# Experts that follow the scan at 52 steps instead of 56, with the chain between them in fewer steps

**Profiler page.** One profiled execution on the slowest core, in us unless ns is written; L12 is line 12 of the kernel. 1 busy time (PEld: TensorE's weight loads), 2 busy tenths in 40 slices (PEclk: granted clock), 3 DMA queues, 4 the chain that ended last, 5 costly groups with the idle time before them and its releaser, 6 DMA issues. The chain is left out here.

```text
span 3398.4 us, 39583 instructions
## 1 busy us (share of the span) xinstructions
PE 3024.2 (89%) x11504; PEld 1714.5 (50%) x11504; DVE 2660.1 (78%) x3528; ACT 2296.8 (68%) x3491; POOL 2356.1 (69%) x1680
## 2 busy tenths in 40 slices
PE   3589999999999999998889999988977799999997
PEld 1156676666676667775334433443422344444442
DVE  5989999999999997554799999999996544555543
ACT  2467676767677666664666677677653588888886
POOL 3578898888888887773587888797784244444443
PEclk7589999999999999999899999999999899999999
DMA  2034444444444444552122222222221122222222
GB/s 96 13 94 133 124 131 130 132 124 124 134 123 129 128 121 132 149 148 85 60 69 69 74 72 66 75 71 69 69 74 60 60 99 99 105 104 105 105 105 90
DMA packets 199619, 335.40 MB, mean 99 GB/s; under 512 B 21379, under 2 KB 57380, under 8 KB 199020
## 3 DMA queue, kind: packets, MB, share of 16 engines
q1 hardware_dynamic: 199404, 332.86, 32.6%
HBM read 325.69 MB, written 7.09 MB: 98 GB/s over the span
## 5 line engine op out<-in xcount | busy, mean ns | idle before, releaser
L1447 POOL TENSOR_TENSOR c_hc<-c_h,c_c_rep 128x1024 f32<-128x1024 f32 x256 | 602.9, 2359 | 196.4 <-DVE c_h L1498 139.3
L1983 POOL TENSOR_TENSOR d_acc<-d_acc,d_prod 128x512 f32<-128x512 f32 x240 | 319.9, 1344 | 450.5 <-DVE d_prod L2051 449.4
L1498 DVE TENSOR_TENSOR_SCAN c_h<-c_decay,c_carry,c_v_ps 128x512 f32<-128x512 f32 x512 | 629.7, 1266 | 0.0
L1940 ACT ACTIVATE d_hmid<-d_up,d_b 128x1024 f32<-128x1024 f32 x512 | 530.7, 1119 | 73.0 <-PE d_up L1835 72.9
L1344 ACT ACTIVATE c_decay<-c_dt,c_a_cols 128x512 f32<-128x512 f32 x512 | 359.4, 719 | 303.9 <-DVE c_h L1498 287.3
L1190 PE MATMUL c_y_ps<-c_hc,ident 128*128 128x512 f32 x1024 | 500.4, 612 | 67.6 <-POOL c_hc L1447 57.3
L708 POOL TENSOR_TENSOR ab_inner_low<-ab_inner,ab_inner_high 128x512 fp32r<-128x512 f32 x264 | 341.1, 1292 | 212.4 <-ACT ab_inner_high L575 210.5
L564 ACT ACTIVATE ab_gate_ps<-ab_gate_ps,ab_raw_d 128x512 f32<-128x512 f32 x264 | 174.4, 661 | 416.3 <-PE ab_gate_ps L409 416.3
L2051 DVE SCALAR_TENSOR_TENSOR d_prod<-d_ring,d_b,d_w_rep 128x512 f32<-128x512 f32 x240 | 180.2, 751 | 267.9 <-PE d_ring L1845 182.4
L690 POOL TENSOR_TENSOR ab_hc<-ab_h,ab_c_rep 128x512 f32<-128x512 f32 x256 | 331.0, 1293 | 72.6 <-DVE ab_h L771 64.4
L696 POOL TENSOR_TENSOR ab_gu_low<-ab_raw_gu,ab_gu_high 128x512 fp32r<-128x512 f32 x264 | 341.2, 1292 | 4.4 <-ACT ab_gu_high L551 4.4
(11 more groups left out here) (240 smaller groups left out, 6544.4 us busy)
## 6 DMA issues: line engine op xcount, KB each, us to landing
ab_raw_gu<-in_b_experts SPq DMA_DIRECT2D x264, 256.0 KB, 3.5
ab_w_rep<-ab_w_scratch SPq DMA_DIRECT2D x264, 256.0 KB, 3.7
c_c_rep<-c_c_scratch SPq DMA_DIRECT2D x256, 256.0 KB, 3.2
d_w_rep<-d_w_scratch SPq DMA_DIRECT2D x256, 256.0 KB
ab_raw_d<-in_b_experts SPq DMA_DIRECT2D x264, 129.0 KB, 2.1
ab_raw_x<-in_xT SPq DMA_DIRECT2D x32, 256.0 KB, 4.9
out<-xT SPq DMA_DIRECT2D x8, 512.0 KB, 10.6
xT<-in_xT SPq DMA_DIRECT2D x1, 3072.0 KB, 12.6
```

Source lines behind the costliest of these rows:

```text
L1447: nc.gpsimd.tensor_tensor(hc[:, q % HC], h[:, q % HR], c_rep[:, q % BC].unsqueeze(1).broadcast_to([P, PAIR, CH]), ALU.mult).then_inc(hc_re ...
L1498: nc.vector.tensor_tensor_scan(out=h[:, q % HR, m, :], data0=decay[:, i % DEC, :], data1=v_ps[m][:], initial=carry[:, i:i + 1], op0=ALU.mu ...
L1940: nc.scalar.activation(hmid[:, (2 * q + r) % HM], up_ps[(2 * q + r + c * 2 * NU) % UP][:], ACT.Gelu, bias=b1[:, e:e + 1]).then_inc(gelu_re ...
L1983: nc.gpsimd.tensor_tensor(acc[:, s, g, :], acc[:, s, g, :], prod[:, q % PR, :], ALU.add).then_inc(add_ready, 1)
```

**Timings so far.**

| | us |
|---|---|
| median of 3 runs | 3405.55 |
| lowest, highest | 3405.06, 3408.46 |
| profiled execution, its time | 3400.28 |
| its span | 3398.4 |

**Task.**

```python
# first layer, scan
A_bar = jnp.exp(A[None, None] * Delta[..., None])
B_bar = 1.0 / A * (A_bar - 1.0) * Bm[..., None, :]
def step(state, xs):
    Ab, Bb, x, c = xs
    state = state * Ab + x[..., None] * Bb
    return (state, jnp.einsum('bdn,bn->bd', state, c))
x = _layernorm(x + scan(x))
# first layer, experts
aff = jax.nn.sigmoid(jnp.dot(x, Wr) + br)
top_v, top_i = jax.lax.top_k(aff, 8)
top_w = top_v / (jnp.sum(top_v, axis=-1, keepdims=True) + 1e-09)   # into w_full, 0 elsewhere
shared = jnp.dot(silu(jnp.dot(x, Wg_s) + bg_s) * (jnp.dot(x, Wu_s) + bu_s), Wd_s) + bd_s
gate = silu(jnp.einsum('th,ehi->eti', x, Wg) + bg[:, None, :])
up = jnp.einsum('th,ehi->eti', x, Wu) + bu[:, None, :]
down = jnp.einsum('eti,eih->eth', gate * up, Wd) + bd[:, None, :]
x = _layernorm(x + shared + jnp.einsum('te,eth->th', w_full, down))
```

**Patch.** The experts start at step 19 of the iteration instead of 23. The links of the chain move to earlier steps, some of them into the same step as the link before (square and variance; keeping the logits and turning them). The projections for the next chunk come at steps 16, 18 and 20 instead of 16, 20 and 22, the first after the weights were turned back instead of before. The links of the second norm keep their distance to `OFF` and so come four steps earlier. The first residual half stays at step 19.

```diff
-    OFF, LAG = 23, 2
+    OFF, LAG = 19, 2
...
-    Q_RES1, Q_MEAN_A, Q_CENTRE_A, Q_SQUARE_A, Q_VAR_A, Q_DEV_A, Q_SCALE_A = 3, 5, 6, 7, 8, 9, 11
-    Q_LOGITS, Q_KEEP, Q_TURN, Q_AFF, Q_PICK, Q_BACK, Q_WEIGHTS, Q_STORE = 12, 13, 14, 15, 16, 18, 19, 20
-    Q_PROJ, Q_SPREAD = (16, 20, 22), (17, 21, 23)
+    Q_RES1, Q_MEAN_A, Q_CENTRE_A, Q_SQUARE_A, Q_VAR_A, Q_DEV_A, Q_SCALE_A = 3, 4, 5, 6, 6, 7, 8
+    Q_LOGITS, Q_KEEP, Q_TURN, Q_AFF, Q_PICK, Q_BACK, Q_WEIGHTS, Q_STORE = 9, 10, 10, 11, 12, 14, 15, 16
+    Q_PROJ, Q_SPREAD = (16, 18, 20), (17, 19, 21)
     Q_RES0, Q_LOAD_X = 19, (12, 26)
     Q_RES_B, Q_MEAN_B, Q_CENTRE_B, Q_SQUARE_B, Q_VAR_B, Q_LOG, Q_SCALE_B = OFF + 1, OFF + 3, OFF + 4, OFF + 5, OFF + 6, OFF + 7, OFF + 8
-    ORDER = ("mean_a", "var_a", "logits", "turn", "proj0", "back", "proj1", "proj2", "mean_b", "var_b")
+    ORDER = ("mean_a", "var_a", "logits", "turn", "back", "proj0", "proj1", "proj2", "mean_b", "var_b")
```

**After the run.** Slower: a run takes 0.55% more time than it did.

The changed kernel takes 3422.3 us (median of 6 runs, 3418.31 to 3428.6) against 3404.56 us before (6 runs): the ratio is 1.0055, with a 95% interval of 1.0045 to 1.0066. It is slower by some 18 us where a gain of 4.5 us was forecast.

The account below looks back on a forecast made before the run. VectorE was taken to pace scans alone, TensorE experts alone, and either one a shared step. A gain of 6.2 to 7.7 us less 3 us for unevenness was put at 4.5 us, giving 3,401 us, range 3,394 to 3,408.

Parts of the forecast that it names:

- The gain of the four steps: First layer: four steps fewer with scans alone and with experts alone, four more shared; 6.2 us, or 7.7 us by plain steps.
- No wait in the step that square and variance now share: Second norm: state sums, 1.06 us, run ahead of the variance, so the square ends in time and no wait is expected.
- The unevenness: Shared steps: uneven work on TensorE and VectorE loses some overlap, 0.4 us for each of seven chunks, 3 us.
- Crowding on TensorE: Third projection, start of the sums and mean in three steps running, 1.9 us each; a reason for the 3 us lost overlap.
- The strongest way to the other side: Seven shared chunks: TensorE and VectorE wait for each other, 2.5 us each, 17.5 us; 3,415 us; slower by over 0.2%: chance 0.10.

**Why the prediction was wrong.**

**Main cause.** The change moved the logarithm and the scale of the second norm (the one behind the experts) from steps 30 and 31 of the iteration to 26 and 27. With only these two put back, the changed kernel took 3404.67 us instead of 3422.3 us: 17.6 us less, as much as the whole loss against the 3404.56 us before. An iteration has 33 steps, one for each expert, but 32 scan tiles. In the last step VectorE has no tile to scan (2.72 us of work less), and ScalarE has no decay to compute ahead of it (0.72 us less). The scale took nothing there: the step lasted 3.80 us without it and 3.82 us with it. Ahead of a step with a tile it takes 1.53 us. The logarithm was not hidden before, but cost 2.06 us over a plain step, and costs 2.67 us now. Together that is 2.14 us in each of six iterations, 12.8 us. Putting the two back alone gives more, 2.47 us an iteration, because the variance then stays five steps ahead of the logarithm and no longer one: the logarithm's step took 5.85 us so, 6.94 us before, and 6.95 us with the rest of the norm, the variance too, put back as well (that kernel took 3404.39 us). With both links two steps later than the change has them, but still ahead of steps with a tile, the kernel took 3425.8 us: moving them helps only if they reach the end.

**The gain of the four steps** was forecast at 6.2 to 7.7 us, from 2.86 us for a step with scans alone, 4.05 us with experts alone and 5.37 us (or a plain 5.0) with both. That held. The first stage became 13.3 us shorter and the third 15.9 us, and four shared steps took 21.7 us: 7.5 us gained. (4 x (2.86 + 4.05 - 5.0) is 7.6, not 7.7, and the first stage took 162.9 / 56 = 2.91 us a step; neither changes the forecast.)

**No wait in the step that square and variance now share**: that held in the iteration looked at. The square ended at 294.38 us and the variance began at 294.66 us, behind the state sums. All links of the first norm and of the routing cost what they had cost before, within 0.05 us.

**The unevenness, 0.4 us a chunk and 3 us in all**, is the step that failed. In the trace the six shared iterations together took 25.0 us more: 12.8 us for the second norm's two links, 7.9 us for crowded steps and 6.2 us for the clock, 26.9 us in all, of which small differences in other steps take 1.9 us off. The prediction took every shared step for equal, apart from how TensorE's extras were spread over them. It looked at which link comes close to which, and not at which step it leaves. That a fixed distance to the experts' first step carries the second norm four steps forward was seen; that it carries it off the one light step was not, though the program says there that no tile is left and the trace before had an interval of 3.82 us among ones of 4.88.

**Crowding on TensorE** (third projection, start of the sums and mean in three steps running) was named as the reason for the loss, and it was there, but sized too small. The steps of the projection behind the state sums, of the start of the sums and of the mean grew by 0.50, 0.38 and 0.70 us, in five iterations, 7.9 us. They are as long in the kernel with only logarithm and scale put back, which comes out even, so they explain why nothing of the 7.5 us was gained, and not why 17.7 us were lost. A later mean pays as much at its new place: with it moved out as well the kernel took 3404.39 us, not less than the 3404.67 us with it left in.

**The clock** was not in the sum at all. Before, TensorE ran the whole shared stage at the full 2.4 GHz. With the packed chain its clock fell to 1.2 GHz for 3.4 us, seven times in the profile, at two places: behind the deviation of the first norm, where it had waited 1.9 us for VectorE, and behind the pick and the share, where it had waited 1.0 and 2.1 us. The Trainium skill (TensorE: Matmul & The Clock Gate, Part 1) says that activity on TensorE is what lifts the throttle on its clock; the trace agrees, in that the clock fell behind these waits; it did not fall behind each of them. An iteration with a fall differs from one without in the steps right behind it, by 1.56 us at the first place and 0.68 us at the second, 6.2 us for the seven. With the packed chain alone, and the experts at their old distance, the kernel took 3410.43 us, 6.2 us over before; iterations without a fall differed by 0.27 us there, and 6.0 of the 7.7 us that its six iterations took more stand in the steps behind falls. With the crowded steps this eats the 7.5 us gained, which is why the kernel with logarithm and scale put back only comes out even (ratio 1.0004, 0.9995 to 1.0014).

**The strongest way to the other side** was put at 3,415 us by engines waiting for each other, 2.5 us a chunk, and the upper bound at 3,408 us. The loss was 4.2 us an iteration (25.0 over six) and in the main of another kind. With the scale alone put back the kernel took 3416.3 us, and with the logarithm too 3404.67 us. Of these 11.6 us the logarithm's own intervals explain 6.1 us, and falls of the clock, nine in one profile and seven in the other, 3.1 us. Whether the edit changed the number of falls or chance did stays open, as each kernel has one profile.

**What to carry to other kernels.**

When two loops of different length run in lockstep (33 experts, 32 tiles), find the steps in which one has nothing to do, and see which links of other chains are hidden there before moving them. Measure a link by the interval from one step to the next, where it stands now and where it will stand; the scale's busy time is the same in both places, its cost was 0.02 us and 1.53 us. Look also at what stands one step ahead: the same logarithm at the same step cost 2.06 us behind the variance's average and 0.97 us with the average five steps away. Where one engine has a long step, give the others work that is due anyway: the packed chain took TensorE's projection away from VectorE's pick, TensorE waited longer there, and its clock fell. With the projection put back beside the pick the clock fell once there instead of five times; the time, 3408.44 for 3410.43 us, did not change clear of its spread.

**What the runs showed of the hardware.**

A wait of TensorE of about 2 us in an otherwise busy stretch (busy 1.90 of 4 us) was followed by 3.4 us at half its clock, with matmul starts 0.42 us apart instead of 0.23. Falls came in every kernel with the packed chain, 5 to 12 times in the shared stage of a profile, and not there in the kernel before, whose waits were at most 1.62 us but for one of 2.10 us. A wait is no sure sign: in iteration 4 of the changed kernel one of 1.88 us at the deviation had no fall behind it, in iterations 2 and 3 there was one. A fall made the intervals behind it differ by up to 1 us (5.93 for 4.95 us) where otherwise they agree to hundredths. Its cost depends on the place: 1.56 us behind the deviation and 0.68 us behind the share in the changed kernel, and nothing to be seen at step 29, ahead of the light end, in the kernel with logarithm and scale at 28 and 29.
